# Placing successive pairs of heads of a windowed attention in different row groups of TensorE

**Trace summary.** One profiled execution on the slowest core, in us unless ns is written; L12 is line 12 of the kernel. 1 busy time (PEld: TensorE's weight loads), 2 busy tenths in 40 slices (PEclk: granted clock), 3 DMA queues, 4 the chain that ended last, 5 costly groups with the idle time before them and its releaser, 6 DMA issues. The chain is left out here.

```text
span 353.2 us, 5194 instructions; the slowest of 8 cores (344.9 to 353.2 us)
## 1 busy us (share of the span) xinstructions
PE 278.3 (79%) x1685; PEld 199.9 (57%) x1685; DVE 203.3 (58%) x599; ACT 155.7 (44%) x437; POOL 150.7 (43%) x241
## 2 busy tenths in 40 slices
PE   6888689998999986999688877058669787678655
PEld 2444466766678865884577743035448664457533
DVE  2388943476547543767975516935962436953221
ACT  1345355443544342445367154045453753534422
POOL 2898764623364576574536312302330605202220
PEclk9699555556899998999999969758957999656976
DMA  4389851000000000000100002000100002000000
GB/s 120 53 264 335 289 123 27 0 2 0 0 2 4 0 1 2 0 0 3 30 1 2 2 0 59 1 0 0 31 3 0 2 3 59 1 0 15 3 0 15
DMA packets 10699, 12.79 MB, mean 36 GB/s; under 512 B 4464, under 2 KB 8624, under 8 KB 10288
## 3 DMA queue, kind: packets, MB, share of 16 engines
q1 hardware_dynamic: 10672, 12.47, 12.4%
HBM read 10.63 MB, written 0.26 MB: 31 GB/s over the span
## 5 line engine op out<-in xcount | busy, mean ns | idle before, releaser
L585 POOL TENSOR_TENSOR low<-low,wqk 128x256 f32<-128x256 f32 (+1 forms) x48 | 34.7, 730 | 31.7 <-DVE low L1536 23.5
L614 POOL TENSOR_TENSOR qr<-rope_a,rope_b 128x512 f32<-128x512 f32 x16 | 20.3, 1266 | 44.2 <-DVE ss L1724 44.2
L621 POOL TENSOR_TENSOR rings<-rings,wmax 128x512 f32<-128x512 f32 x16 | 16.7, 1045 | 47.8 <-DVE wmax L1757 47.6
L1536 DVE SCALAR_TENSOR_TENSOR low<-low,ps 128x256 f32<-128x256 f32 (+1 forms) x48 | 19.8, 417 | 28.9 <-ACT wqk L732 28.7
L731 ACT ACTIVATE low<-ps 128x256 f32<-128x256 f32 (+1 forms) x48 | 18.4, 383 | 40.6 <-PE ps L1020 27.0
L1019 PE MATMUL ps<-xt,gate_w 128*128 128x256 f32 (+1 forms) x96 | 31.1, 407 | 6.2 <-DVE low L1536 6.1
L503 POOL TENSOR_TENSOR rings<-rings,key_before 128x512 f32<-128x512 f32 x16 | 20.3, 1270 | 25.8 <-ACT rings L696 23.6
L1314 PE MATMUL ps<-ident,qr 128*128 128x128 f32 x64 | 15.2, 384 | 19.1 <-DVE qr L1735 10.7
L1020 PE MATMUL ps<-xt,up_w 128*128 128x256 f32 (+1 forms) x96 | 29.9, 395 | 0.0
L823 ACT ACTIVATE rings<-ps,wmax 128x128 f32<-128x128 f32 x64 | 22.6, 369 | 15.7 <-DVE wmax L1750 15.7
L1032 PE MATMUL ps<-down_w,low 128*128 128x128 f32 (+1 forms) x192 | 29.1, 285 | 0.5 <-POOL low L585 0.5
(11 more groups left out here) (256 smaller groups left out, 636.4 us busy)
## 6 DMA issues: line engine op xcount, KB each, us to landing
down_w<-in_down_w SPq DMA_DIRECT2D x1, 1536.0 KB, 18.0
wqkv<-in_wqkv SPq DMA_DIRECT2D x2, 768.0 KB, 13.3
vte<-vt SPq DMA_DIRECT2D x12, 128.0 KB, 2.3
gate_w<-in_gate_w SPq DMA_DIRECT2D x1, 1408.0 KB, 12.9
up_w<-in_up_w SPq DMA_DIRECT2D x1, 1408.0 KB, 16.5
w<-in_w SPq DMA_DIRECT2D x2, 341.0 KB, 8.9
wqk<-in_wqk SPq DMA_DIRECT2D x1, 512.0 KB, 5.1
wo<-in_wo SPq DMA_DIRECT2D x2, 256.0 KB, 13.6
```

The source lines that it names most:

```text
L585: G.tensor_tensor(hid[0:n, k % 2, :], sil[0:n, k % 2, :], up[0:n, k % 2, :], ALU.mult).then_inc(m_hid, 1)
L614: G.tensor_tensor(qr[:, u, :], rope_a[u % 2][:], rope_b[u % 2][:], ALU.add).then_inc(d["rot"], 1)
L1536: V.scalar_tensor_tensor(sil[0:n, k % 2, :], sil[0:n, k % 2, :], 1.0, ps[0:n, k % 2, 0:TH], ALU.add, ALU.mult).then_inc(m_silu, 1)
```

**Old kernel.**

- median of 3 executions: 355.25 us (355.06 to 355.87)
- span of the profiled execution, slowest core: 353.2 us
- spans of the eight cores: 344.9 to 353.2 us
- TensorE matmuls busy: 278.3 us, 79%
- VectorE busy: 203.3 us, 58%
- ScalarE busy: 155.7 us, 44%
- GpSimd busy: 150.7 us, 43%

**Computes.**

```python
x = x + _L0_attn_ref(_layernorm(x), ...)      # the change lies in here
x = x + _L0_ffn_ref(_layernorm(x), ...)       # 8 experts
x = x + _L1_attn_ref(_layernorm(x), ...)      # state space
x = x + _L1_ffn_ref(_layernorm(x), ...)       # two layers of windowed attention and MLP

# in _L0_attn_ref: D_MODEL, N_HEADS, HEAD_DIM, WINDOW = 128, 16, 8, 128
qkv = x @ qkv_w + qkv_b
q, k, v = jnp.split(qkv, 3, axis=-1)
# _local_attention: blocks of 128 queries, keys of the block and of the 127 tokens before
scores = jnp.einsum('bhnqd,bhnkd->bhnqk', qb, kb) * scale
scores = jnp.where(allowed, scores, NEG)
attn = jax.nn.softmax(scores, axis=-1)
out = jnp.einsum('bhnqk,bhnkd->bhnqd', attn, vb)
```

**Modification.** Heads 2r and 2r+1 sat in row group r // 2, columns 2 (r % 2) and the next one; now they sit in row group r % 4, columns 2 (r // 4) and the next one. The host lays the weights and biases out to match. Number, shape and order of the instructions stay.

```diff
             def scores0(p):
                 qb, r = p // 8, p % 8
-                g, first = r // 2, max(qb - 1, 0) * P
+                g, first = r % 4, max(qb - 1, 0) * P
                 slot = slice(SLOT * g, SLOT * (g + 1))
...
                 for a in range(2):
-                    t, bank_ = 2 * (r % 2) + a, pair_bank(p)
+                    t, bank_ = 2 * (r // 4) + a, pair_bank(p)
                     o = a * 2 * P + (0 if qb else P)
                     last = T.matmul(ps[:, bank_, o:(a + 1) * 2 * P], qk[slot, t, qb * P:(qb + 1) * P].bitcast(F32R),
                                     qk[slot, 4 + t, first:(qb + 1) * P].bitcast(F32R), start=True, stop=True)
...
         for h in range(NH0):
-            grp, t = h // 4, h % 4
+            grp, t = h // 2 % 4, 2 * (h // 8) + h % 2
             for r in range(3):
                 cols = slice(SLOT * grp + 8 * r + 8, SLOT * grp + 8 * r + 16)
```

**Effect.** Change in run time: -0.62%.

The new layout takes 353.36 us against 355.06 us (medians of ten executions each). In one of its ten, one half of the chip ran at a lower clock and the time was 365.75 us; such executions are left out of every ratio and of all medians and means from here on, which puts the new layout's median at 352.60 us. The ratio is 0.9938, with a 95% interval of 0.9915 to 0.9962: 0.62% or about 2.2 us less (1.3 to 3.0 us).

A forecast was written before the change was run, and what follows sets the result against it. TensorE's queue was taken to set the pace from 48 to 80 us at half clock. At most 3 x 0.42 + 0.2 = 1.5 us was gained, about 1.1 us kept, giving 354.1 us, range 352.5 to 356.0.

The forecast's parts named there:

- Row groups work side by side: First attention, 48 to 80 us: score matmuls in different 32-row groups overlap; four places fall 1.22 to about 0.80 us, 1.7 us less.
- Pairs 0 and 1 at full clock: Score matmuls of the first two pairs, beside a wait for loads: perhaps 0.2 us more gain.
- The place of pairs 24 and 25: Fourth place, feeding exponentials that TensorE waits for at 78.85 us; its 0.42 us saving was to count half.
- the other three: Places up to 71.54 us, ahead of the transposes of `mixed` that lead to the experts: 3 x 0.42 us.
- a wait of TensorE at 78.85 us: TensorE waiting for exponentials fed by the fourth place; the reason given for counting that place half.
- The sum, 3 x 0.42 + 0.2 = 1.5 us: Three places in the first attention plus pairs 0 and 1: at most 1.5 us gained.
- The experts' loop and what follows: Experts' loop between engines and the later tuned order: should keep about 1.1 us of at most 1.5 us.
- The clock, at half until about 82 us: Strongest rival: two more microseconds at half clock cost about 1 us net, ending near 356.2 us; slower by over 0.2%: 0.13.

**Why the prediction was right in its course, and where its steps were off.**

The main cause of the 0.62% is that the score matmuls of two neighbouring pairs now run side by side in different groups of 32 rows, at half clock, in a stage where TensorE sets the pace. Four score matmuls take 0.80 us from start to modelled end instead of 1.22. The experts begin 1.5 us earlier (59.8 us after the first score instead of 61.3), of which 1.34 us had been reached where both kernels still ran at half clock; the clock then took some of it and gave more back. With the neighbours kept apart at all five places by a one-column matmul over all rows, the new layout took 0.9988 of the time before (0.9949 to 1.0027), about the same as the old layout with the same matmuls (1.0010, 0.9942 to 1.0079). With half of the latent branch's value products left out, which takes 1.7 us of TensorE out of the same stage and leaves the rows alone, the old layout took 0.9929 and the new one 0.9861: time taken from TensorE here is worth as much from other work, and the two savings add up.

- *Row groups work side by side, so each of four places falls from 1.22 to 0.80 us.* Right at all four (pairs 12 and 13, 18 to 20, 22 and 23, 24 and 25), read beforehand from pairs 15 and 16, which already lay in two groups. Pairs 0 and 1 at full clock went from 0.66 to 0.44 us, as estimated. The Trainium skill, page "TensorEngine Tiling (Array Packing)", section "Key Properties", says that different tiles can load weights and multiply in parallel; the trace agrees, with six matmuls in three row groups in the 0.80 us of two.
- *The place of pairs 24 and 25 counts half, the other three in full.* Wrong on both sides. The place of pairs 18 to 20 gave nothing: the wait for the exponentials ahead of pair 21 grew from 0.16 to 0.58 us, and with pair 19 kept apart by a one-column matmul at that place alone the wait was gone and the time no worse (0.9903). The 0.16 us already stood in the trace before, so TensorE was not busy there without a gap. The place of pairs 24 and 25 counted in full: the lead went from 1.03 us behind pair 23 to 1.45 us at pair 26. The forecast had halved it for a wait of TensorE at 78.85 us. But the idle time of 0.42 us on record there is of the weight loads alone. The matmuls of pair 26 began 0.58 us after the values ahead of them, just as those of pair 18 did, which waited for nothing. TensorE before:

```profile
65.06 0.65 PE L960 MATMUL ps<-rings,v 128*9 128x128 f32 x8
65.64 1.22 PE L927 MATMUL ps<-qk 32*128 32x256 f32 x6
...
78.27 0.65 PE L960 MATMUL ps<-rings,v 128*9 128x128 f32 x8
78.85 0.79 PE L927 MATMUL ps<-qk 32*128 32x256 f32 x2
```

The sum, 3 x 0.42 + 0.2 = 1.5 us, also leaves out the half place that it speaks of (0.2 us). That 1.5 us arrived at the experts is luck: the errors cancelled, the lead had been 1.34 us at the transposes of `mixed` and 1.09 us at those of `xn`, and a higher clock just ahead of the experts gave 0.42 us.
- *The experts' loop and what follows keep about 1.1 us.* This term was mis-sized, and no row stood behind it. The whole fell by 2.2 us by the ratio (1.3 to 3.0), twice the 1.1 us. Whether more came out at the end than the 1.5 us at the experts is not shown, for the interval holds both. The forecast of 354.1 us was 0.7 us above the median of all ten, inside its range.
- *The clock, at half until about 82 us, may come back no earlier or dip again elsewhere, which would cost 1 us.* The kernel before already dipped again: 0.95 was granted from 81 to 84 us and 0.50 from 85 to 90. The new layout dipped for longer on its slowest profiled core (0.80 granted between 88 and 112 us instead of 0.93, and the last expert matmul 2.1 us later in spite of the lead), and it gave back more in the last layers (0.89 instead of 0.80). Over all cores it went the good way: 112.6 us at half clock per core, against 119 to 120 before (on other chips), and 110.8 against 118.0 on one chip with half the latent products left out in both. The loss did not come.

What stays open is how much of the gain is the lead and how much the clock. Between cores of one kernel a microsecond more at half clock goes with about 0.25 us more span (a fit over all executions), and by that the 7 us less at half clock would be worth 1.7 us, most of the layout's 2.1 us in the mean span of a core. Against that stands the saving of latent products alone: its cores won 1.9 us in the mean with 1 us less at half clock. The two kernels with five added matmuls were 6 us lower at half clock too and won nothing, but those matmuls cost TensorE some 2 us, which may have eaten it. The runs show that time taken from TensorE here comes out at the end; they don't divide it.

**What to carry to other kernels.**

Where matmuls use 32 rows of the array, look in the trace for neighbours in one row group and neighbours in two, at the same clock, before writing anything: the two durations price each place, though not what of it reaches the end (here 0.42 us at each of four places, of which one gave nothing). Order heads so that the matmuls that stand next to each other in TensorE's queue, not those that share an output bank, lie in different groups, and expect nothing where a matmul at the place or just behind it waits for another engine. Pairs 9 and 10 lie in two groups in both kernels and still took 1.34 us in both, since pair 10 waited for exponentials that ended at 41.68 us (41.06 + 0.62):

```profile
41.06 0.62 ACT L687 ACTIVATE rings<-ps,maxes 128x128 f32<-128x128 f32 x2 [1.20 <-DVE maxes L1414]
41.18 1.34 PE L927 MATMUL ps<-qk 32*128 32x256 f32 x4
```

Read in each row what is idle: a gap in the weight loads is no gap in the matmuls. The clock's dips can lie elsewhere once the work has changed, so judge a small saving by many executions and all cores, not by the slowest core of one trace.

**What the runs showed of the hardware.**

- A matmul of one column over all 128 rows between two pairs of 32-row matmuls cost 0.41 us at half clock on top of ending the overlap (1.56 us against the 1.15 us of two pairs in one group), though it has one column: it began 0.73 us after the pair ahead of it started, where two streams of 256 columns take 0.43 us (an estimate: two thirds of 1.22 - 0.58 us, where 1.22 is the group of four and 0.58 one matmul alone). The Trainium skill, page "TensorEngine Tiling (Array Packing)", section "Key Properties", says that a change of the tiling mode drains TensorE; these 0.73 us agree, and so does the pair that is followed by transposes, 54.31 - 53.59 = 0.72 us.
- Matmuls of different row groups did not start in the order of the program. Two pairs in two groups (first, second matmul of one pair, then those of the next) took 0.80 us, no more than one pair, though in strict order only the second and third could overlap, and the group would take an estimated 0.21 us more. Narrow windows of the timeline show how many had begun by then: one of pairs 12 and 13 (one group) and two of pairs 15 and 16 (two groups) before, three of pairs 18 to 20 (three groups) after:

```profile
48.37 0.58 PE L927 MATMUL ps<-qk 32*128 32x256 f32 x1
55.36 0.58 PE L927 MATMUL ps<-qk 32*128 32x256 f32 x2
64.61 0.59 PE L927 MATMUL ps<-qk 32*128 32x256 f32 x3
```

The windows are 48.40 to 48.60, 55.40 to 55.60 and 64.65 to 64.85 us. The second matmul of a pair carries the signal that the pair is done; the ones that begin together carry none, and those that carry it begin 0.38 us later. So the first matmul of the second pair began ahead of the second matmul of the first. Before the change the six matmuls of pairs 18, 19 and 20, with 18 and 19 in one group, took the 1.22 us of four. The Trainium skill, page "TensorE: Matmul & The Clock Gate", section "Architectural detail: the array is 16× 32×32, not 1× 128×128", says that TensorE's queue can pull weight loads ahead of matmuls under way; here whole matmuls of another row group went ahead.
- Five such matmuls of one column, some 2 us more for TensorE, cost the old layout nothing that an interval of 0.7% on either side could show, while 1.7 us less gained 0.7%. The time at half clock was 114.3 us per core with them and 120.1 without, means that are uncertain by 3 to 4 us each; whether full-array work between the small matmuls did that, no run here tells.
